# Attention bodies on smaller tiles: three single score banks, an output bank per four heads and half the queries, gates in the weights

## The chip, the cores and the metric

One core of a Trainium2 chip. It has a tensor engine (PE, its weight loads shown apart as PEld), a vector engine (DVE), a scalar engine (ACT), a general engine (POOL) and a sync engine (SP) that here only issues DMAs; each works through a queue of its own, and the queues meet at semaphores. Matmuls write to PSUM, eight banks of 128 x 512 floats, and the other engines read them there. The metric is the time on the device in microseconds, lower is better. TensorE is granted one of two clocks, 1.2 or 2.4 GHz; the profile gives the mean as a share of the faster one (0.5 to 1.00).

## The reference, cut to what matters

Two sequences (b) of 1024 tokens with 256 channels pass through one cross attention block, a DiT block, a second block with windowed and top-k attention, and a mixture of experts. There are five attentions, all with 16 heads of 16 channels:

```python
x0: x = x + attn(ada_ln(x), ctx 77 keys) @ Wp + bp
s1: x = x + gate_a * (attn(q, k, v of x, 1024 keys) @ W_proj + b_proj)
x1: x = x + attn(ln(x), ctx 77 keys) @ W_cproj + b_cproj
w2: x = x + g_msa * (attn in shifted windows of 128 keys @ w_so + b_so)
t2: x = x + g_mca * (attn over the 16 best of 77 keys @ w_co + b_co)
attn = softmax(q @ k.T / sqrt(16)) @ v        # per head
```

The row maximum is taken off the scores ahead of the exponential, as jax's softmax does. After x1 and t2 an MLP follows (m1, m2), at the end the mixture.

## The kernel before, in words

Every engine has its own hand-written program over the same schedule, and the order within each queue is fixed as written. For each call (an attention of one batch; ten in all, in the order x0, s1, x1, w2, t2, twice each) PE runs the body, the transposes of the next but one layer's input, the next call's projections, and this call's output projection (`post`). An s1 body works like this:

- **First pass.** Scores are computed once with queries on the partitions, only for the row maxima. `first_pass` (L661) issues one 128 x 512 matmul, DVE takes the maximum (`maxima`, L1353, one 128 x 512 reduce per head, 128 queries and 512 keys), 16 maxima are turned into rows (`turn`, L696, copied on DVE at L1372), and SP writes them with two DMAs (L1835) as an additional row of q. The first two head pairs (`wide`, L681, L1365) use 1024-wide reduces and run ahead of all scores; the others are side tasks, packed some 2.2 to a step into the steps of the group ahead.
- **Steps.** A step is two heads with 512 queries against 128 keys: two matmuls (`scores`, L730) into a slot of two banks, one exponential of 128 x 1024 on ACT (L1067). There are 128 steps in an s1 body, in four groups of four heads and all queries, and 16 in the others. The scores of step i wait for the exponential of step i-2, since they alternate between slots 0 and 1.
- **Values.** After each second step, `values` multiplies eight tiles of exponentials by v into slot 2 (L758, L753 in windows), which holds four heads and all queries in two banks.
- **Normalise and pack.** At the end of a group DVE turns slot 2 (L1420), takes reciprocals (L1423), multiplies (L1424) and turns back (L1435, in w2 L1432), which are four 1024-wide steps; SP copies the 16 rows of each of four heads into `ht` (`pack`, L1844). Values of the next group wait for the turn, since there is only the one output slot.

Slot 3 holds the first pass and the turns, as one slot of two banks in the other attentions and as two halves of one bank in s1; ahead of the steps and outside the bodies the four slots go round. `post` (L525, weights `wa`) waits for all four packs, and in s1, w2 and t2 its `update` multiplies the result by the gate on DVE (L1470) ahead of adding it to x (L1472). The top-k attention t2 has its own first pass in which DVE looks for the 16 best of the keys.

## Time and profile before

| | |
|---|---|
| median of 3 runs | 1977.64 us (1959.4 to 1978.5) |
| profiled execution | 1976.14 us, its span 1974.3 us |
| mean granted clock | 0.759 |
| PE, DVE, ACT, POOL busy | 75%, 62%, 35%, 22% of the span |
| s1 bodies | 223.6 to 492.7 and 525.4 to 803.3 us |
| x bodies (4), w2 (2), t2 (2) | about 47, 51 and 117 us each |

The page prints one execution. Its busy lines are means over the whole span, so the stage windows tell more: each gives a stretch of time with the busy time of each engine and the granted clock in it. The wait tables say which engine stood still for which; a reader should look at the time between two equal instructions (the pace of a step) rather than at one engine's share.

### The profile page before, as it was taken

Reading aid. Unit: us, or ns where it says so; the run is one execution under the profiler, and the core shown is the slowest. Engines: PE = TensorE matmul, PEld = TensorE weight load, DVE = VectorE, ACT = ScalarE, POOL = GpSimd, SP = SyncE. Lnnn points to the kernel's source line nnn. Section 1 sums busy time; section 2 is a strip of 40 time slices with the busy share of each in tenths; the row PEclk is TensorE's granted clock in tenths of the full one; section 3 lists DMA queues with packets and bytes.
Section 4 is the critical chain, followed back from the end, with each engine's and each line's share of the span. In section 5 each row is a group of like instructions: output and inputs, shape, how many; then the busy total and the mean of one; then the engine's idle time right before and its main releaser. Section 6 shows DMA issues by size and latency. Waiting matters only on the chain. (4 is left out here: it accounts for less than half of the span.)

```text
span 1974.3 us, 25134 instructions
## 1 busy us (share of the span) xinstructions
PE 1476.6 (75%) x9073; PEld 709.3 (36%) x9073; DVE 1214.5 (62%) x3159; ACT 683.9 (35%) x820; POOL 441.8 (22%) x366
## 2 busy tenths in 40 slices
PE   5668878988878888675889566445345989799997
PEld 4233511111311111322456344223223466555665
DVE  5555686673686664455553656798798866534443
ACT  1324034458125447432444223233133112243331
POOL 3412043000030000053210443375474530000000
PEclk9566676589856579856799586756655999889998
DMA  5432401000500000313102462301301400000000
GB/s 184 117 65 47 106 16 38 1 6 7 112 1 1 6 6 6 78 38 60 44 1 47 86 147 37 72 1 17 59 1 22 136 30 1 12 1 11 11 6 16
DMA packets 51709, 81.69 MB, mean 41 GB/s; under 512 B 14973, under 2 KB 24963, under 8 KB 51331
## 3 DMA queue, kind: packets, MB, share of 16 engines
q1 hardware_dynamic: 37762, 55.08, 12.1%
q10 hardware_dynamic: 10272, 13.47, 4.0%
q0 software_dynamic: 3552, 11.54, 2.0%
q8 instruction: 73, 1.20, 0.3%
q14 instruction: 50, 0.40, 0.1%
HBM read 52.05 MB, written 17.25 MB: 35 GB/s over the span
## 5 line engine op out<-in xcount | busy, mean ns | idle before, releaser
L1067 ACT ACTIVATE area<-psum 128x1024 f32<-128x1024 f32 (+1 forms) x352 | 351.0, 1022 | 504.0 <-PE psum L730 443.8
L1353 DVE TENSOR_REDUCE mhalves<-psum 128x1 f16<-128x512 f32 x384 | 246.0, 688 | 118.8 <-PE psum L661 112.1
L758 PE MATMUL psum<-area,vs 128*32 128x512 f32 (+1 forms) x1408 | 268.5, 850 | 59.8 <-DVE area L1420 58.6
L1691 POOL TENSOR_SCALAR vare<-mv 128x8 f32<-128x8 f32 x16 | 3.9, 246 | 1124.6 <-DVE mv L1302 1124.6
L730 PE MATMUL psum<-qs,ks 49*128 49x512 f16 (+1 forms) x640 | 205.4, 512 | 10.7 <-DMA qs<-mt 4.8
L661 PE MATMUL psum<-ks,qs 48*128 48x512 f16 x384 | 169.7, 510 | 52.9 <-DVE mhalves L1353 52.3
L525 PE MATMUL psum<-ht,wm 128*128 128x512 f16 x576 | 129.2, 385 | 14.2 <-ACT area L1091 8.2
L661 PEld LDWEIGHTS psum<-ks,qs 48*128 48x128 f16 x384 | 31.8, 98 | 283.9 <-DVE mhalves L1353 204.7
L525 PE MATMUL psum<-wm,area 128*128 128x256 f16 (+1 forms) x904 | 114.0, 288 | 8.0 <-DVE area L1601 2.4
L669 PE MATMUL psum<-ks,qs 48*128 48x77 f16 (+1 forms) x1024 | 55.1, 259 | 86.0 <-DVE m L1353 28.0
L716 PE MATMUL psum<-identf,vs 128*77 128x128 f32 x256 | 56.8, 395 | 78.5 <-POOL vs L1744 58.5
L1353 DVE TENSOR_REDUCE m<-psum 128x8 f16<-128x616 f32 (+1 forms) x96 | 88.0, 937 | 42.1 <-PE psum L669 41.2
L1420 DVE STREAM_TRANSPOSE area<-psum 128x1024 f32<-128x1024 f32 x40 | 49.9, 1247 | 99.5 <-PE psum L758 94.0
L525 PE MATMUL psum<-wa,ht 128*128 128x256 f32 (+1 forms) x512 | 97.8, 352 | 11.4 <-DMA ht<-onorm 10.5
L525 PE MATMUL psum<-ht,wa 128*128 128x512 f16 x336 | 84.5, 416 | 28.0 <-issue 27.6
L525 PEld LDWEIGHTS psum<-wm,area 128*128 128x128 f16 (+1 forms) x904 | 96.2, 107 | 23.0 <-issue 4.4
L1275 DVE SCALAR_TENSOR_TENSOR area<-psum,cols,area 128x1024 f16<-128x1024 f32 (+1 forms) x34 | 37.9, 1123 | 101.7 <-ACT area L981 101.7
L525 PEld LDWEIGHTS psum<-wa,ht 128*128 128x128 f32 (+1 forms) x512 | 82.5, 163 | 26.0 <-issue 12.1
L525 PE MATMUL psum<-ks,area 128*128 128x256 f16 x672 | 82.7, 281 | 11.7 <-issue 6.7
L525 PEld LDWEIGHTS psum<-ht,wm 128*128 128x128 f16 x576 | 56.5, 99 | 85.6 <-ACT area L1091 10.2
L1579 DVE TENSOR_TENSOR area<-onorm,area 128x512 f16<-128x512 f32 x56 | 38.8, 693 | 74.2 <-ACT area L1137 74.2
L525 PE MATMUL psum<-ht,ks 128*128 128x512 f16 x336 | 83.4, 385 | 0.0
(207 smaller groups left out, 2379.0 us busy)
## 6 DMA issues: line engine op xcount, KB each, us to landing
scratch<-area SPq DMA_DIRECT2D x28, 512.0 KB, 5.6
ht<-onorm SPq DMA_DIRECT2D x160, 64.0 KB, 2.3
qs<-scratch SPq DMA_DIRECT2D x60, 128.0 KB, 4.3
qs<-scratch ACTq DMA_DIRECT2D x60, 128.0 KB, 4.4
ks<-scratch SPq DMA_DIRECT2D x24, 128.0 KB, 4.2
ks<-scratch ACTq DMA_DIRECT2D x24, 128.0 KB, 6.8
stage<-in_L_xcond_w_m_dram POOLq DMA_DIRECT2D x12, 256.0 KB, 3.6
stage<-in_L_xcond_e_w_dram POOLq DMA_DIRECT2D x12, 256.0 KB, 3.1
```

The lines of the kernel that those rows point to most:

```text
L525: mm = pe.matmul(dst, lhs, rhs, start=(i == 0), stop=(i == len(pairs) - 1))
L661: mm = pe.matmul(sl[k][:, 0:512], qs[rows(j, KS), p, t * P:(t + 1) * P], ks[rows(j, KS), p, n * 512:(n + 1) * 512], start=True, stop=True)
L669: mm = pe.matmul(sl[k][:, j * 512 + q * nk:j * 512 + (q + 1) * nk], qs[rows(j, KS), p, t * P:(t + 1) * P], ks[rows(j, KS), p, lo:lo + nk], ...
L716: mm = pe.transpose(sl[k][0:S, j * 512 + q * P:j * 512 + (q + 1) * P], src[:, j, q, :], identf[:, :])
L730: mm = pe.matmul(sl[k][0:nk, j * 512:(j + 1) * 512], ks[rows(j, KS + 1), p, lo:lo + nk], qs[rows(j, KS + 1), p, n * 512:(n + 1) * 512], st ...
L758: mm = pe.matmul(sl[2][32 * r:32 * r + 32, n * 512:(n + 1) * 512], vs[0:nk, vt, h, :], e[0:nk, :], start=(kt == 0), stop=(kind != "self" o ...
L1067: act.activation(pr[0:nk, n % RP, :], src[0:nk, :], ACT.Exp, scale=SCALE).then_inc(free(("s", a, b, i)), 1)
L1275: dve.scalar_tensor_tensor(out=st[:, j % 2, 1, 0:n], in0=src[:, 0:n], scalar=cols[:, col:col + 1], in1=st[:, j % 2, 0, 0:n], op0=ALU.add, ...
L1353: dve.tensor_reduce(dst, v, AX.X, ALU.max, negate=True).then_inc(free(("p1", a, b, p, u)), 1)
L1420: dve.transpose(turned, sl[2]).then_inc(sem("free2"), 1)
L1579: dve.tensor_tensor(hid3[:, 1, ch, :], hid32[:, ch % 2, :], hid3[:, 0, ch, :], ALU.subtract).then_inc(sem("low"), mark("low", "moe", b, r, ...
L1691: pool.tensor_scalar(vare[:], mv[:, :, 1], LN_EPS[i], None, ALU.add).then_inc(sem("vare"), mark("vare", i, b))
```

## The change

- A **unit** is now a head pair and one half of the queries (`UNITS`, 16 of them), and a group is two units: four heads and half the queries. There are eight groups in a body in place of four, and as many steps as before.
- **Scores** go to three single banks in turn (banks 0 to 2). A step takes two banks, one for each head, and both waits stand ahead of its first matmul. The exponentials are 128 x 512, two per step, in a ring of 14 buffers.
- **Output** goes to one bank (bank 3). The normalise chain is half as wide and runs twice as often, its result goes to one of two halves of `onorm`, and each group is packed by DMAs of 512 columns: 32 of them per body in place of 16, and 48 in w2, where the shift by 64 cuts half of them in two.
- **First pass.** Slots 2 and 3, both of two banks, are used in turn for it. In s1 a task is two matmuls (both heads of the pair at once) and one reduce of 2 x 512 to two maxima; there are 128 tasks per body, 22 ahead of the steps and then one per step, with none in the last 22. The 1024-wide `wide` form is gone. Turns are for a unit (8 x 128 in place of 16 x 128), 16 per body in place of 8, with two DMAs each.
- **Gates.** POOL multiplies the output weights of s1, w2 and t2 by the gate into `wog`, once per call, in its part of the layer norm; `post` uses that and the multiply on DVE goes. Each half of `post` waits only for the packs of its half of the queries, except in w2. ACT waits for the packs, not only for `on`, ahead of an MLP.
- The DMA scratch is 8192 bytes.

```diff
-MP = 4
-RP = 7
+MP = 8
+RE = 14
...
+UNITS = [(4 * c + 2 * gg + r, n) for c in range(CC) for n in range(2) for gg in range(2) for r in range(2)]
+NG = len(UNITS) // 2
...
-    return [(2 * g + r, n, k) for g in range(H // GH) for k in range(nk) for n in range(2) for r in range(2)]
+    return [(2 * g + r, kt) for g in range(NG) for kt in range(nk) for r in range(2)]
...
+        return [(t, n) for t in range(4) for n in range(2)]
+    return [None]
...
+    parts = len(first_pass_units(kind))
+    per = len(steps_of(kind)) // NG
+    tasks = [("p1", u, x) for u in range(len(UNITS)) for x in range(parts)]
+    lead = {"self": 22, "top": 4}.get(kind, 6)
+    start, ahead = tasks[:lead], [[] for _ in range(per * NG)]
+    for i, t in enumerate(tasks[lead:]):
+        ahead[i].append(t)
+    if kind != "top":
+        after = 2 if kind == "self" else 1
+        for u in range(len(UNITS)):
+            i = (u + 1) * parts - 1 + after - lead
+            if i < 0:
+                start.insert(start.index(("p1", u, parts - 1)) + 1 + after if i < -1 else len(start), ("t", u))
+            else:
+                ahead[i].append(("t", u))
...
+        pr = area[:, 0:RE * 512].rearrange("p (r n) -> p r n", r=RE)
+        turned = area[:, 7168:7680]
+        onh = onorm[:].rearrange("p (r n) -> p r n", r=2)
...
-        sl = [psum[:, k, :] for k in range(4)] + [psum[:, 3, 512:1024]]
+        sl = [psum[:, k, :] for k in range(4)] + [psum[:, k // 2, k % 2 * 512:k % 2 * 512 + 512] for k in range(4)]
+        SB, OB = 4, 7
+        shared = {0: (4, 5), 1: (6, 7), 4: (0,), 5: (0,), 6: (1,), 7: (1,)}
...
+            for other in shared.get(k, ()):
+                m = seen.get(("opened", other), 0)
+                if m > seen.get(("waited", k, other), 0):
+                    seen[("waited", k, other)] = m
+                    pe.wait_ge(sem(f"free{other}"), m)
...
-                        k = open_slot(pe, ("p1", a, b, p, u), "half")
-                        j, t, n = units[u]
-                        mm = pe.matmul(sl[k][:, 0:512], qs[rows(j, KS), p, t * P:(t + 1) * P],
-                                       ks[rows(j, KS), p, n * 512:(n + 1) * 512], start=True, stop=True)
+                        q, kh = units[x]
+                        t = 4 * n + q
+                        for j in range(2):
+                            mm = pe.matmul(sl[k][:, j * 512:(j + 1) * 512], qs[rows(j, KS), p, t * P:(t + 1) * P],
+                                           ks[rows(j, KS), p, kh * 512:(kh + 1) * 512], start=True, stop=True)
...
-                def wide_pass(p, u):
...
+                def scores(i, u, kt):
+
+                    p, n = UNITS[u]
+                    sub = 2 * step_no[(a, b, i)]
+                    k = [open_slot(pe, ("s", a, b, i, j), SB + (sub + j) % 3) for j in range(2)]
...
-                            mm = pe.matmul(sl[k][0:nk, j * 512:(j + 1) * 512], ks[rows(j, KS + 1), p, lo:lo + nk],
-                                           qs[rows(j, KS + 1), p, n * 512:(n + 1) * 512], start=True, stop=True)
-                    mm.then_inc(sem(f"full{k}"), 1)
+                            pe.matmul(sl[k[j]][0:nk, :], ks[rows(j, KS + 1), p, lo:lo + nk],
+                                      qs[rows(j, KS + 1), p, n * 512:(n + 1) * 512], start=True, stop=True).then_inc(sem(f"full{k[j]}"), 1)
...
+                    g, (p, n) = u // 2, UNITS[u]
+                    if kt == 0:
+                        open_slot(pe, ("o", a, b, g), OB, signals=False)
+                    for r in range(GH):
+                        emptied(pe, ("s", a, b, i + r // 2, r % 2))
...
-                wo = att_views(a)[2]
+                wo = att_views(a)[2] if ATT[a]["gate"] is None else wog[:, b]
                 pe.wait_ge(sem("ld_" + a), at("ld_" + a, "all"))
+                if ATT[a]["gate"] is not None:
+                    pe.wait_ge(sem("wog"), at("wog", a, b))
                 for g in range(2):
-                    pe.wait_ge(sem(f"pack{g}"), at(f"pack{g}", a, b, H // GH - 2 + g))
-                for g in range(2):
+                    for r in range(2):
+                        pe.wait_ge(sem(f"pack{r}"), at(f"pack{r}", a, b, (6 if ATT[a]["kind"] == "win" else 4 + 2 * g) + r))
...
+                    for j in range(2):
+                        n = 2 * step_no[(a, b, i)] + j
+                        if n >= RE:
+                            act.wait_ge(sem("pv"), (n - RE) // 4 + 1)
+                        filled(act, ("s", a, b, i, j))
+                        src = sl[SB + n % 3]
+                        f = dict(func=ACT.Identity) if kind == "top" else dict(func=ACT.Exp, scale=SCALE)
+                        act.activation(pr[0:nk, n % RE, :], src[0:nk, :], **f).then_inc(free(("s", a, b, i, j)), 1)
...
-                        act.wait_ge(sem("on"), at("on", *dve_done, H // GH - 1))
+                        for g in (NG - 2, NG - 1):
+                            act.wait_ge(sem(f"pack{g % 2}"), at(f"pack{g % 2}", *dve_done, g))
...
+                        dst, v = mhalves[:, u % 2, kh, :, q:q + 1], src
...
-                        dve.transpose(onorm[:], turned).then_inc(sem("on"), mark("on", a, b, g))
...
+                    if gn >= 2:
+                        dve.wait_ge(sem(f"pack{gn % 2}"), at(f"pack{gn % 2}", *group_key(gn - 2)))
+                    dve.transpose(onh[:, gn % 2], turned).then_inc(sem("on"), mark("on", a, b, g))
...
-                    update(a, b, g, ATT[a]["gate"])
+                    update(a, b, g, None)
...
+                if s in ATT and d["gate"] is not None:
+                    pool.wait_ge(sem("ld_" + s), at("ld_" + s, "all"))
+                    gated = [c for c in ATT_CALLS if ATT[c[0]]["gate"] is not None and c in calls]
+                    k = gated.index((s, b))
+                    if k >= B:
+                        filled(pool, ("post", *gated[k - B], 1))
+                    pool.tensor_tensor(wog[:, b], att_views(s)[2], gates[:, d["gate"], b, :].unsqueeze(1).to_broadcast([P, CC, C]), ALU.mult
+                                       ).then_inc(sem("wog"), mark("wog", s, b))
+                    pool.wait_ge(sem("wog"), at("wog", s, b))
...
+                                sp.dma_start(qs[64 * j + ROWM:64 * j + ROWM + 1, p, n * 512:(n + 1) * 512].rearrange("o (t n) -> o t n", t=4),
+                                             mt[4 * j:4 * j + 4, u % MP, :]
+                                             ).then_inc(sem(f"mrow{u % MP}"), mark(f"mrow{u % MP}", a, b, u, by=16))
...
+                        for to, lo, m in shifted(kind, n):
+                            sp.dma_start(ht[D * (h % 8):D * (h % 8) + D, b, h // 8, to:to + m], onh[32 * j:32 * j + D, gn % 2, lo:lo + m]
+                                         ).then_inc(sem(f"pack{gn % 2}"), mark(f"pack{gn % 2}", a, b, g, by=16))
...
+        nc = _bacc.Bacc("TRN2", target_bir_lowering=False, num_devices=1, dynamic_dma_scratch_size=8192)
```

PE's queue in the s1 body, in a group's later steps with first-pass work, before (L730 scores, L661 first pass, L758 values; free0 and free1 are the two score slots, free3 and free4 the halves of slot 3):

```order
L661 MATMUL psum<-ks,qs 128x512 [waits free3]
L730 MATMUL psum<-qs,ks 128x512 [waits free0]
L730 MATMUL psum<-qs,ks 128x512
L661 MATMUL psum<-ks,qs 128x512 [waits free4]
L661 MATMUL psum<-ks,qs 128x512 [waits free3]
L730 MATMUL psum<-qs,ks 128x512 [waits free1]
L730 MATMUL psum<-qs,ks 128x512
L661 MATMUL psum<-ks,qs 128x512 [waits free4]
L758 MATMUL psum<-area,vs 32x512 [waits free1,free0,free2]
```

and at the same place of the change (L723 scores, L669 first pass, L749 values; free4 to free6 are the three score banks, free2 and free3 the two slots of the first pass):

```order
L723 MATMUL psum<-qs,ks 128x512 [waits free5,free4]
L723 MATMUL psum<-qs,ks 128x512
L669 MATMUL psum<-ks,qs 128x512 [waits free2]
L669 MATMUL psum<-ks,qs 128x512
L749 MATMUL psum<-area,vs 32x512 [waits free6,free4,free5]
L749 MATMUL psum<-area,vs 32x512 x3
L723 MATMUL psum<-qs,ks 128x512 [waits free4,free6]
L723 MATMUL psum<-qs,ks 128x512
L669 MATMUL psum<-ks,qs 128x512 [waits free3]
L669 MATMUL psum<-ks,qs 128x512
L723 MATMUL psum<-qs,ks 128x512 [waits free6,free5]
L723 MATMUL psum<-qs,ks 128x512
```

Each step's scores now wait for two releases, of which the second is that of the first head of the step just ahead; a step has one first-pass pair between its scores and the next.

SP's queue in the x1 body of batch 1, from its sixth turn, before (`qs<-mt` are rows of maxima, `ht<-onorm` the packs):

```order
L1835 DMA qs<-mt 1x8x128 [waits free4]
L1835 DMA qs<-mt 1x8x128
L1835 DMA qs<-mt 1x8x128 [waits free3]
L1835 DMA qs<-mt 1x8x128
L1844 DMA ht<-onorm 16x1024 [waits on]
L1844 DMA ht<-onorm 16x1024 x3
L1835 DMA qs<-mt 1x8x128 [waits free4]
L1835 DMA qs<-mt 1x8x128
L1844 DMA ht<-onorm 16x1024 [waits on]
L1844 DMA ht<-onorm 16x1024 x3
```

and in the change, from its ninth turn:

```order
L1816 DMA qs<-mt 1x4x128 [waits free3]
L1816 DMA qs<-mt 1x4x128
L1816 DMA qs<-mt 1x4x128 [waits free3]
L1816 DMA qs<-mt 1x4x128
L1828 DMA ht<-onorm 16x512 [waits on]
L1828 DMA ht<-onorm 16x512 x3
L1816 DMA qs<-mt 1x4x128 [waits free3]
L1816 DMA qs<-mt 1x4x128
L1816 DMA qs<-mt 1x4x128 [waits free3]
L1816 DMA qs<-mt 1x4x128
L1828 DMA ht<-onorm 16x512 [waits on]
L1828 DMA ht<-onorm 16x512 x3
```

The rows of maxima are half as long and there are twice as many; from the tenth turn on every two turns are followed by a pack of four DMAs.

## Rows read from the trace of the kernel before

**Rows 1.** Page: granted clock in 40 slices of the span, tenths of full speed.

```profile
PEclk9566676589856579856799586756655999889998
```

**Rows 2.** Windows: length, busy us (x instructions) per engine, clock, DMA share, GB/s.

```profile
223.60:492.70 269.10, 223.25 (x1034) 38.69 (x1034) 175.43 (x267) 127.50 (x128) 38.78 (x39) 0.72 0.05 13
525.40:803.30 277.90, 231.58 (x1033) 39.14 (x1034) 177.63 (x268) 127.82 (x128) 16.20 (x11) 0.69 0.06 11
...
568.00:766.00 198.00, 168.66 (x758) 27.38 (x760) 133.56 (x224) 94.55 (x94) 16.20 (x11) 0.68 0.02 3
457.00:492.70 35.70, 31.07 (x222) 6.40 (x223) 3.76 (x6) 33.36 (x36) 0.00 (x0) 1.00 0.05 9
826.30:873.00 46.70, 31.29 (x232) 8.61 (x232) 28.85 (x52) 15.99 (x16) 24.72 (x23) 0.51 0.28 60
1091.10:1142.20 51.10, 30.04 (x520) 21.62 (x520) 34.27 (x53) 17.23 (x17) 27.86 (x27) 0.57 0.42 80
1259.90:1376.70 116.80, 45.01 (x321) 28.17 (x322) 109.66 (x802) 36.02 (x48) 78.84 (x52) 0.56 0.08 13
```

**Rows 3.** Waits of 267 to 457: engine, line, releaser, total, times, longest.

```profile
PEld psum L661 <- DVE mhalves L1353: 103.1, 126, 3.8
ACT area L1067 <- PE psum L730: 98.1, 80, 3.7
```

**Rows 4.** Lines of 267 to 457: xcount, busy, mean ns, idle before.

```profile
L1353 DVE TENSOR_REDUCE mhalves<-psum 128x1 f16<-128x512 f32 x192 | 122.8, 688 | 57.5 <-PE psum L661 54.4
```

**Rows 5.** PE timeline at half clock: start, us, instructions, [idle before].

```profile
343.42 1.03 PE L730 MATMUL psum<-qs,ks 49*128 49x512 f16 x2
...
345.41 0.61 PE L661 MATMUL psum<-ks,qs 48*128 48x512 f16 x1
345.94 1.94 PE L758 MATMUL psum<-area,vs 128*32 128x512 f32 x8
347.81 0.61 PE L661 MATMUL psum<-ks,qs 48*128 48x512 f16 x2
```

**Rows 6.** PE timeline at full clock, same stage.

```profile
286.47 0.39 PE L661 MATMUL psum<-ks,qs 48*128 48x512 f16 x1
...
287.78 0.39 PE L661 MATMUL psum<-ks,qs 48*128 48x512 f16 x1
```

**Rows 7.** ACT timeline: half clock (first and last of 8), then the tail.

```profile
344.55 1.02 ACT L1067 ACTIVATE area<-psum 128x1024 f32<-128x1024 f32 x1 [3.10 <-PE psum L730]
...
360.70 1.02 ACT L1067 ACTIVATE area<-psum 128x1024 f32<-128x1024 f32 x1 [0.37 <-PE psum L730]
...
469.62 5.74 ACT L1067 ACTIVATE area<-psum 128x1024 f32<-128x1024 f32 x6
```

**Rows 8.** Lines of the whole run, each shape apart; last, DVE timeline.

```profile
L758 PE MATMUL psum<-area,vs 77*32 77x512 f32 x384 | 89.3, 1037 | 52.2 <-DVE area L1420 52.2
...
L525 PE MATMUL psum<-wa,ht 128*128 128x256 f32 x320 | 76.7, 399 | 11.4 <-DMA ht<-onorm 10.5 <-DVE area L1275 0.8
...
L1420 DVE STREAM_TRANSPOSE area<-psum 128x1024 f32<-128x1024 f32 x40 | 49.9, 1247 | 99.5 <-PE psum L758 94.0 <-PE psum L753 5.0
...
L1424 DVE TENSOR_TENSOR area<-area,rec 128x512 f32<-128x512 f32 x40 | 36.3, 907 | 1.4
...
L1470 DVE TENSOR_TENSOR onorm<-psum,gates 128x1024 f32<-128x1024 f32 x20 | 24.5, 1223 | 46.2 <-PE psum L525 45.7
...
L1041 ACT ACTIVATE ks<-psum 128x616 f32<-128x616 f32 x32 | 21.3, 672 | 26.3 <-issue 24.8 <-DVE ks L1399 1.4
...
230.02 10.27 DVE L1365 TENSOR_REDUCE m<-psum 128x1 f16<-128x1024 f32 x9
```

**Rows 9.** SP queue by line: issue ns min/median/max.

```profile
L1835 SPq DMA_DIRECT2D qs<-mt x128: 620/629/975, 57.2 to 1225.6; - x128
...
L1844 SPq DMA_DIRECT2D ht<-onorm x160: 507/589/1475, 87.6 to 1525.2; - x160
```

**Rows 10.** PE timeline of the x1 body of batch 0: its first scores.

```profile
835.43 0.65 PE L730 MATMUL psum<-qs,ks 49*77 49x512 f16 x2
```

More of the change, by code:

```diff
@@ L62 @@
 ATT_ORDER = ["x0", "s1", "x1", "w2", "t2"]
+ATT_CALLS = [(name, b) for name in ATT_ORDER for b in range(B)]
 MLP = {
@@ L211, in build @@
     marks = marks or {}
-    seen, count, ring, half = {}, {}, [0], [0]
+    seen, count, ring, inside = {}, {}, [0, 1, 2, 3], [False]
     sched = schedule(stop)
@@ L322, in build, with group_key, shifted @@
                 step_no[(a, b, i)] = len(step_no)
[L323 removed]
+            for g in range(NG):
                 group_no[(a, b, g)] = len(group_no)
[L328 to L343 removed]
+        def group_key(n):
+            return next(k for k, v in group_no.items() if v == n)
+        def shifted(kind, n):
+            if kind != "win":
+                return [(n * 512, 0, 512)]
+            return [(SHIFT, 0, 512)] if n == 0 else [(512 + SHIFT, 0, 512 - SHIFT), (0, 512 - SHIFT, SHIFT)]
+        def open_slot(pe, key, k=None, signals=True):
+            if k is None:
+                k = next(r for r in ring if r >= 2 or not inside[0])
+                ring.remove(k)
+                ring.append(k)
             n = seen.get(("opened", k), 0)
@@ L763, in attn @@
                 start, ahead = side_plan(kind)
-                side(start, None)
+                inside[0] = True
+                side(start)
                 steps = steps_of(kind)
-                for i, (p, n, kt) in enumerate(steps):
-                    scores(i, p, n, kt)
+                for i, (u, kt) in enumerate(steps):
+                    scores(i, u, kt)
                     side(ahead[i][:1])
@@ L1440, in attn @@
                 steps = steps_of(kind)
-                per = len(steps) // (H // GH)
-                for i, (p, j, kt) in enumerate(steps):
+                per = len(steps) // NG
+                for i in range(len(steps)):
                     side(ahead[i])
-                    if i > GH and i % per in (2, 3):
-                        normalize(p // 2 - 1, i - i % per - 1, i % per - 2)
-                for part in range(2):
-                    normalize(H // GH - 1, len(steps) - 1, part)
-            def group_key(n):
-                return next(k for k, v in group_no.items() if v == n)
+                    if i >= per + 2 and (i - 2) % per == 0:
+                        normalize((i - 2) // per - 1)
+                for g in range(NG):
+                    if (g + 1) * per + 2 >= len(steps):
+                        normalize(g)
             added = []
@@ L1847, in attn @@
                 side(start)
                 steps = steps_of(kind)
-                per = len(steps) // (H // GH)
-                for i, (p, j, kt) in enumerate(steps):
+                per = len(steps) // NG
+                for i in range(len(steps)):
                     side(ahead[i])
-                    if i > GH and i % per == 2:
-                        pack(p // 2 - 1)
-                pack(H // GH - 1)
+                    if i >= per + 2 and (i - 2) % per == 0:
+                        pack((i - 2) // per - 1)
@@ L1856, in _ @@
+                for g in range(NG):
+                    if (g + 1) * per + 2 >= len(steps):
+                        pack(g)
             names = [s[1] for s in sched if s[0] == "attn"] + [s[1] for s in sched if s[0] == "down"]
```

334 lines of the change are left out of this document (121 added, 213 removed).

## The prediction

> **What bounds the kernel now.** I read the page's slices first, then the windows by stage, then waits and timelines inside the longest stage. The granted clock changes between 0.5 and 0.9 from slice to slice and is full only late [rows 1]: much of the run is at 1.2 GHz. The windows show where the time lies: the two s1 bodies take 269.1 and 277.9 us, 28% of the span, an x body 46.7, w2 51.1, t2 116.8 [rows 2]. In the long middle of an s1 body, where first pass and steps run together, no engine is full: PE 168.7 of 198 us, DVE 133.6, ACT 94.6, at a clock of 0.68 [rows 2]. The waits say why. PE's loads for the first pass stand 103.1 us for DVE's reduces, ACT stands 98.1 us for scores [rows 3], and DVE, busy 122.8 us with reduces of 688 ns, stands 57.5 us, nearly all for PE [rows 4]. That is a ring of three engines through small PSUM slots: each waits for the next in turn. At half clock eight exponentials start in 16.15 us (344.55 to 360.70), 2.31 us a step [rows 7]. Only in the last quarter, without first-pass work, is the clock 1.00: 35.7 us, ACT busy 33.4 of them, so ACT sets the pace there [rows 2], at 5.74/6 = 0.96 us a step [rows 7]. t2 is DVE's: 109.7 of 116.8 us [rows 2].
>
> **The change, part by part.**
>
> *s1, scores.* Scores of a step now wait for the first exponential of the step just ahead, no longer of the one before that. The chain from scores to scores is one matmul time, since the two heads run side by side (0.60 us at half clock, 0.39 at full, by the first-pass matmuls of the same shape [rows 5, 6]), 0.10 to the exponential (scores of 343.42 end at 344.45, ACT starts at 344.55 [rows 5, 7]), one exponential of 128 x 512, and back to PE 0.06, an estimate somewhat below that 0.10. That operation is not in the trace: half of 1.02 is 0.51, a 128 x 616 one takes 0.672 [rows 7, 8]. The line through 616 and 1024 columns gives 0.59, which I take. So 1.35 us at half, 1.14 at full clock.
>
> *s1, two steps.* A matmul and the values behind it take 2.40 us at half clock (345.41 to 347.81 [rows 5]) and 1.31 at full (286.47 to 287.78 [rows 6]). Two steps then take 1.35 + 0.40 for the further matmul of a first-pass pair (two take 0.61 to their end [rows 5], and the next starts ahead of that) + 2.40 = 4.15 us at half clock, **2.1 a step**, against 2.31 now; the bounds are 2.0 (exponential 0.51, pair hidden) and 2.3 (as now). At full clock PE and ACT need 1.14 + 0.22 (0.40 by 1.31/2.40) + 1.31 = 2.67, 1.34 a step. DVE decides there: a reduce of 2 x 512 is 128 x 1024, 10.27/9 = 1.14 us [rows 8], one per step, and with the turns and normalisations between 1.38, so **1.4 a step**. Per body DVE's reduces cost 128 x 1.14 = 146 us, against 32 x 1.14 + 192 x 0.688 = 169 now.
>
> *s1, the sum.* What share of the time is at full clock? The middle of the second body has a mean of 0.68, which between 0.5 and 1.0 is 36% of the time at full clock [rows 2]; I take that again. The stretches that lift the clock now are those without first-pass work at a group's end; the change spreads one task to each step and has no such stretch until the last 22 steps, while output changes hands seven times rather than three. Then 1/(0.36/1.4 + 0.64/2.1) = 1.78 us, 106 steps 189 us. The last 22 steps take 3.75/2 = 1.87 at half, 1.23 at full clock, 35 us mixed. The lead: 22 reduces of 1.14 and 4 us for the first turns, 29. Seven changes of the output bank and the turns 6, the last normalise 3. Together 262 us, **-7 and -16, -23 for both**. With a share of 0.2 it is +3, with 0.6 about -52.
>
> *Normalise.* A chain is 1.247 + 0.35 + 0.907 + 1.24 = 3.75 us now [rows 8]. Halved in width I take 0.72 + 0.18 + 0.6 + 0.72 = 2.25 (below it half of 3.75, above it no less than now). Eight are 18 us where four were 15: 3 more on DVE per body, hidden where DVE waits for PE, and not in t2.
>
> *x bodies.* Of the lead to the first scores, 9.1 us (826.3 to 835.43 [rows 2, 10]), eight reduces with their turns are in the way; six are now: a quarter, -2.3. The last normalise is 1.5 shorter, and PE's values stood 52.2 us over six bodies for the turn of the output slot [rows 8], 2.2 us at each of 24 hand-overs, of which the shorter turn saves some 0.3 three or four times. Together -5 each, **-20** (bounds 0 and -30). w2 shares that but has four more packs a group in half its groups: -2.5 each, **-5**.
>
> *t2.* +3.2 on DVE for the normalise, -2.45 for two gate multiplies of 1.22 [rows 8], **+2** for both.
>
> *Gates and posts.* The multiply goes from DVE to POOL, 12 times 1.22 us [rows 8]. It is on the path only where DVE's next body starts right after: -2.4 and -2. Posts stood 10.5 us for packs [rows 8]; half of `post` now needs only groups long packed, except that the second half keeps the last: -7.5. **-11** (0 to -15). POOL's added products lie beside other work, since POOL is busy for 38.8 and 16.2 us of the two s1 bodies and 27.9 of w2's 51.1 [rows 2]; without that cover they cost some 1.2 us a call.
>
> *The sum* -23 - 20 - 5 + 2 - 11 = -57, from the profiled execution's 1976.1: **1919 us**. That run lies 1.5 us below the median of those shown.
>
> *A queue that is moved.* SP issues a row of maxima in 0.629 us, a pack in 0.589 [rows 9]. The Trainium skill ("DMA: Bandwidth & Descriptors", section "Issuing engines are not separate DMA queues") says that the time to initiate a DMA is usually small relative to the DMA itself; by that, twice as many issues would cost nothing, the sum stays at 1919 and rival C below falls away. The rows are against it for 2 KB: there are now 32 and 32 issues in an x body, 20.1 + 18.8 = 39 us of its 46.7, with 48 packs in w2 some 48 of 51.1. I count it at nothing in the sum, since 39 is below what the body needs, and as a rival.
>
> **The rivals.**
>
> *A, full clock through s1.* With 1.4 a step the middle is 148 us, the last steps 27, with lead, changes and end 38 more: 213 us, -121 for both, and -34 elsewhere: **1821**. For it: PE's work per time rises with every wait that goes, and the last quarter now is at 1.00 [rows 2]. Against it: that quarter has PE busy 31.1 of 35.7 us [rows 2], and the new chain has PE wait for ACT in each step.
>
> *B, half clock through s1, slower than now.* The place is the wait of scores on the exponential just ahead: PE stands some 0.75 us in every step, filled only by a first-pass pair of 0.4, and never gets the even run of matmuls ahead of which the clock rises now. Then a middle of 2.1 to 2.2 a step is 223 to 233, the last 22 steps at 1.87 are 41, with 38 more 302 to 312 us a body: +57 to +77, less 34: **1999 to 2019**, 2009. It decides if under a tenth of the middle is at full clock: at a tenth, 2.0 a step, an s1 body is 290 us, +33 for both, which the -34 elsewhere just pays for. The rows for it: 2.31 a step now where the clock is at half, with ACT waiting 98.1 us [rows 3, 7]; against it: PE's idle share in the middle falls, if anything. The Trainium skill ("TensorE: Matmul & The Clock Gate", section "A second HAM failure mode: psum-queue depth-cycling") describes a kernel of 512-column matmuls that cycles through PSUM banks, whose short idle gaps make the clock go up and down. By that rule A would not come, and the time is the forecast's or B's; the trace agrees so far that the middle, with its waits on banks, is between the levels (0.68) and the quarter without them at 1.00 [rows 2].
>
> *C, SP sets the pace of x and w2.* A row of maxima must land before its scores. With a tenth between issues the 39 us are 43, and they can begin only when the first turn is done, some 3 us into the body (a third of its lead): 46 of 46.7, and 53 + 3 = 56 in w2. The x bodies gain nothing and w2 loses 5 each, 35 us more than the forecast: **1954**. For it: 39 of 46.7 us [rows 2, 9]; against it: the issues need no engine but SP, and the median is under the body's need.
>
> **How the numbers follow.** Forecast 0.48, its own range 1875 to 1950 (clock share 0.6 to 0.2, and the bounds of the small terms). A 0.16, B 0.17, C 0.13, anything else 0.06. The range takes in all of C, most of the lower half of B and the upper half of A: **1820 to 2010**. About 1% (20 us) is what a measurement tells from no change. Faster by more: nearly all of the forecast, A, half of C: 0.68. Within: the forecast's upper end, half of C, a little of B: 0.16. Slower: B: 0.16.
>
> **What would show it.** Reduces of 128 x 1024 at 1.14 and exponentials of 128 x 512 near 0.59; in the s1 middle a granted clock near 0.68 with 1.78 a step (A: 1.00 and 1.4, B: 0.52 and 2.1); PE waiting for ACT rather than DVE ahead of scores; the gate multiply gone from DVE ahead of the lead; x bodies near 42 us. If SP's issues follow each other without idle time in the x bodies, C holds. The prediction is wrong if the step costs at a given clock are not 2.1 and 1.4, or if the clock's share leaves 0.2 to 0.6.

## The result and the profile after

The changed kernel takes 1873.99 us (median of 4, 1858.94 to 1874.9), 0.950 of the kernel before (95% interval 0.942 to 0.957; its median beside these runs 1970.4). The forecast was 1919, with a range of 1820 to 2010: the direction and the range held, and the gain was 96 us where 57 were forecast (those from a run of 1976.1). The profiled execution took 1874.9 us, its span is 1873.0, 101.3 less than before.

The page of the changed kernel, the span, the busy line and the granted clock in 40 slices, to be read beside [rows 1]:

```profile
span 1873.0 us, 27130 instructions
...
PE 1367.9 (73%) x9137; PEld 705.7 (38%) x9137; DVE 1225.1 (65%) x3203; ACT 717.9 (38%) x1204; POOL 451.9 (24%) x372
...
PEclk9565769999689977567995767567557998799998
```

A slice is 46.8 us; the two s1 bodies lie in slices 5 to 10 and 11 to 16, and now show 9 in slices 7 to 10 and 8 and 9 in 12 to 14. The windows say the same. In order: both s1 bodies, their middles (steps with first-pass work), their ends, the x1 body of batch 1, w2 of batch 1, t2 of batch 0. The columns are those of [rows 2].

```profile
222.20:448.00 225.80, 160.23 (x1042) 32.44 (x1042) 177.94 (x205) 138.93 (x256) 40.05 (x40) 0.87 0.06 16
480.40:710.10 229.70, 166.58 (x1041) 32.59 (x1042) 173.82 (x205) 138.94 (x256) 16.23 (x11) 0.83 0.08 14
248.40:416.60 168.20, 125.49 (x851) 25.09 (x851) 149.62 (x173) 114.12 (x211) 40.05 (x40) 0.91 0.07 20
506.20:670.50 164.30, 123.40 (x851) 24.84 (x847) 146.05 (x173) 114.07 (x211) 16.23 (x11) 0.92 0.03 6
416.60:448.00 31.40, 22.27 (x150) 4.80 (x151) 3.74 (x8) 24.81 (x46) 0.00 (x0) 0.95 0.02 6
670.50:710.10 39.60, 30.48 (x152) 5.17 (x151) 3.79 (x8) 24.87 (x46) 0.00 (x0) 0.66 0.02 4
806.40:850.60 44.20, 33.89 (x240) 10.38 (x240) 32.67 (x76) 17.24 (x32) 17.23 (x12) 0.50 0.21 40
1081.10:1136.30 55.20, 32.58 (x528) 21.76 (x528) 40.42 (x77) 17.37 (x32) 18.26 (x13) 0.60 0.29 53
1164.10:1282.40 118.30, 49.81 (x321) 30.90 (x322) 110.09 (x804) 37.51 (x64) 79.85 (x53) 0.57 0.08 15
```

From these and the same stretches of before, the change of each stage beside its term of the prediction:

| stage | before, us | after, us | change | forecast |
|---|---|---|---|---|
| s1 | 269.1 + 277.9 | 225.7 + 229.7 | -91.6 | -23 |
| x (4 bodies) | 188.1 | 184.0 | -4.1 | -20 |
| w2 | 102.9 | 111.8 | +8.9 | -5 |
| t2 | 234.8 | 237.2 | +2.4 | +2 |
| all else | 901.5 | 884.7 | -16.8 | -11 |

Nearly the whole gain is s1's, at four times its forecast; the rest nearly cancels. Counting scores matmuls in the stretches at either clock gives, for the s1 middles:

| | share of time at full clock | us a step at full | at half |
|---|---|---|---|
| before | 0.41, 0.35 | 1.76, 1.75 | 2.34, 2.37 |
| after | 0.81, 0.84 | 1.50, 1.47 | 2.12, 2.21 |
| forecast | 0.36 | 1.4 | 2.1 |

The waits of the s1 middle after (248.4 to 416.6), to be read beside [rows 3, 4]:

```profile
ACT area L1058 <- PE psum L723: 97.0, 65, 48.5
...
PE psum L723 <- ACT area L1058: 22.7, 40, 0.6
...
DVE mhalves L1348 <- PE psum L669: 15.4, 33, 1.6
PEld psum L669 <- DVE mhalves L1348: 12.7, 15, 1.5
```

The first pass no longer stops: PE's loads wait 12.7 us for DVE's reduces where they waited 103.1, DVE 15.4 us for PE where it waited 54.4. Of ACT's 97.0 us, 48.5 are one wait that began ahead of the first scores; inside the middle it stands 48.5 where it stood 98.1. The wait of scores for the exponential just ahead is there (22.7 us, and more in waits without a named releaser). PE at full clock in the middle of s1, beside [rows 6]:

```profile
330.42 0.39 PE L723 MATMUL psum<-qs,ks 49*128 49x512 f16 x2
330.64 0.38 PE L669 MATMUL psum<-ks,qs 48*128 48x512 f16 x2
331.60 0.39 PE L723 MATMUL psum<-qs,ks 49*128 49x512 f16 x2 [0.57 <-issue]
331.81 0.39 PE L669 MATMUL psum<-ks,qs 48*128 48x512 f16 x2
332.14 1.06 PE L749 MATMUL psum<-area,vs 128*32 128x512 f32 x8
333.13 0.39 PE L723 MATMUL psum<-qs,ks 49*128 49x512 f16 x2
```

From 330.42 to 333.13 are two steps, 2.71 us. The durations of the new forms, by the page's costliest lines and then by lines of the whole run with each shape apart:

```profile
L1058 ACT ACTIVATE area<-psum 128x512 f32<-128x512 f32 (+1 forms) x768 | 417.6, 593 | 421.5 <-PE psum L723 304.1
L1348 DVE TENSOR_REDUCE mhalves<-psum 128x2 f16<-128x1024 f32 x256 | 304.6, 1221 | 35.3 <-PE psum L669 33.2
```

```profile
L749 PE MATMUL psum<-area,vs 77*32 77x512 f32 x384 | 89.9, 1029 | 78.4 <-DVE area L1402 78.4
...
L1402 DVE STREAM_TRANSPOSE area<-psum 128x512 f32<-128x512 f32 x80 | 56.5, 706 | 86.8 <-PE psum L749 85.7
```

The exponential takes 0.593 us and the turn 0.706, as estimated, the reduce 1.221 instead of 1.14. PE's values in the x and t2 bodies wait 78.4 us for the turn of the output bank, where it was 52.2 [rows 8]: shorter each time, but with twice as many turns.

### The profile page after: what moved, and what is told of

It reads as the page before. It is cut to its first block and busy times, and to the rows that moved or that the text cites. A ratio compares the mean times of both kernels' runs of the same rounds, so it can differ in the third digit from the quotient of the medians.

```text
span 1873.0 us, 27130 instructions
## 1 busy us (share of the span) xinstructions
PE 1367.9 (73%) x9137; PEld 705.7 (38%) x9137; DVE 1225.1 (65%) x3203; ACT 717.9 (38%) x1204; POOL 451.9 (24%) x372
## 5 line engine op out<-in xcount | busy, mean ns | idle before, releaser
L1058 ACT ACTIVATE area<-psum 128x512 f32<-128x512 f32 (+1 forms) x768 | 417.6, 593 | 421.5 <-PE psum L723 304.1
L1348 DVE TENSOR_REDUCE mhalves<-psum 128x2 f16<-128x1024 f32 x256 | 304.6, 1221 | 35.3 <-PE psum L669 33.2
L749 PE MATMUL psum<-area,vs 128*32 128x512 f32 (+1 forms) x1408 | 243.7, 774 | 87.3 <-DVE area L1402 87.3
L723 PE MATMUL psum<-qs,ks 49*128 49x512 f16 (+1 forms) x640 | 150.2, 461 | 93.7 <-ACT area L1058 66.8
L723 PEld LDWEIGHTS psum<-qs,ks 49*128 49x128 f16 (+1 forms) x640 | 38.6, 102 | 291.0 <-issue 274.5
L669 PE MATMUL psum<-ks,qs 48*128 48x512 f16 x512 | 113.4, 438 | 44.9 <-DVE mhalves L1348 43.3
L1402 DVE STREAM_TRANSPOSE area<-psum 128x512 f32<-128x512 f32 x80 | 56.5, 706 | 86.8 <-PE psum L749 85.7
L707 PE MATMUL psum<-identf,vs 128*77 128x128 f32 x256 | 62.0, 423 | 56.0 <-ACT area L1058 34.5
L749 PEld LDWEIGHTS psum<-area,vs 128*32 128x32 f32 (+1 forms) x1408 | 30.9, 119 | 165.1 <-DVE area L1402 108.5
L1132 ACT ACTIVATE onorm<-psum,wm 128x512 f32<-128x512 f32 x56 | 38.5, 688 | 112.4 <-PE psum L530 112.4
```

Of the source, the lines that this page charges most:

```text
L669: mm = pe.matmul(sl[k][:, j * 512:(j + 1) * 512], qs[rows(j, KS), p, t * P:(t + 1) * P], ks[rows(j, KS), p, kh * 512:(kh + 1) * 512], star ...
L707: mm = pe.transpose(sl[k[j]][0:S, q * P:(q + 1) * P], src[:, j, q, :], identf[:, :])
L723: pe.matmul(sl[k[j]][0:nk, :], ks[rows(j, KS + 1), p, lo:lo + nk], qs[rows(j, KS + 1), p, n * 512:(n + 1) * 512], start=True, stop=True).t ...
L749: mm = pe.matmul(sl[OB][32 * r:32 * r + 32, :], vs[0:nk, vt, h, :], e[0:nk, :], start=(kt == 0), stop=(kind != "self" or kt == TB - 1), ti ...
L1058: act.activation(pr[0:nk, n % RE, :], src[0:nk, :], **f).then_inc(free(("s", a, b, i, j)), 1)
L1132: act.activation(hid32[:, ch % 2, :], src[:, n * 512:(n + 1) * 512], **f).then_inc(sem("silu"), mark("silu", "moe", b, r, ch))
```

## The experiments

The theory after the result: the new form of the first pass (a pair of matmuls, one reduce, two slots of two banks) is what shortens the s1 step and what keeps the clock up. Rivals: the single score banks and split exponentials do it; PE is merely kept busier; or the forecast's small terms were mis-sized. All runs but e1 start from the changed kernel. The table of the s1 middles stands behind e7.

**e1, the clock through added work.** The kernel before, each single first-pass matmul of s1 twice:

```diff
-                        mm = pe.matmul(sl[k][:, 0:512], ...)
+                        for _ in range(2):
+                            mm = pe.matmul(sl[k][:, 0:512], ...)
```

> The kernel before, with each single first-pass matmul of s1 issued twice into the same bank (the second result is the one used). Theory 1: the s1 gain of the change is the clock; TensorE, kept busier, is granted full clock for longer, and a step at full clock (1.76 us before) is shorter than one at half (2.35). Then the middle of the s1 bodies goes from 0.35 to 0.41 of its time at full clock to over 0.8, and in spite of 384 added matmuls the time falls or stays: 1930 to 1975 us. Rival: the steps' own waits decide and the clock only follows; then 2.1 added matmuls of 0.2 to 0.4 us a step lengthen the ring of PE and DVE: 2000 to 2050 us, clock unchanged.

Measured: 2027.6 us, 1.035 of before (1.027 to 1.043). The share of full clock stayed at 0.40 and 0.46, a step took 1.90 to 1.98 us at full and about 3.0 at half clock. More work for PE, put on DVE's way, does not raise the clock; the rival's figures came.

**e2, the first pass in its old form.** Single matmuls and 512-wide reduces, two tasks a step:

```diff
-        return [(t, n) for t in range(4) for n in range(2)]
+        return [(t, n, j) for t in range(4) for n in range(2) for j in range(2)]
...
-        ahead[i].append(t)
+        ahead[i // 2].append(t)
...
-                        for j in range(2):
-                            mm = pe.matmul(sl[k][:, j * 512:(j + 1) * 512], ...)
+                        mm = pe.matmul(sl[k][:, 0:512], ...)
```

> The changed kernel with the first pass of s1 as before in form: one matmul of one head per task, one reduce of 128x512, 256 tasks per body, two per step instead of one pair. All else of the change stays. Theory 1: the pair of matmuls with one reduce per step is what holds the clock up. Then the share of full clock in the s1 middle falls from 0.82 to under 0.5, a body takes 255 to 270 us instead of 228, and the run 1930 to 1960 us. Rival: the single score banks and the split exponentials hold it up. Then the share stays over 0.75, DVE pays 2 x 0.69 instead of 1.22 per step, a body takes 240 to 248, the run 1895 to 1915 us.

Measured: 1981 to 2048 us in four runs, more than either theory expected. The lowest is the profiled one, with a mean clock of 0.764; the others had 0.736, 0.721 and 0.716 and took 2018 to 2048. One program thus ranges over 67 us with the clock that it is granted. A step takes 1.83 to 1.88 us at full clock. Even the lowest run is not below the kernel before (median 1970.7 beside it): with the first pass in its old form, in two banks, the change gains nothing.

**e3, only the reduce split.** The pair stays, DVE reads it with two instructions:

```diff
-                        dst, v = mhalves[:, u % 2, kh, :, q:q + 1], src
+                        dve.tensor_reduce(mhalves[:, u % 2, kh, 0, q:q + 1], src[:, 0], AX.X, ALU.max, negate=True)
+                        dst, v = mhalves[:, u % 2, kh, 1, q:q + 1], src[:, 1]
```

> The changed kernel with only the reduce of a first-pass pair split into two of 128x512; the matmuls stay a pair. If DVE sets the pace of the s1 middle at full clock (DVE was busy 149.6 of 168.2 us), 0.16 us per step are added: 106 x 0.16 = 17 us and 3 in the lead, +20 per body, 1900 to 1915 us. If the chain of PE and ACT sets it, under 5 us per body, 1870 to 1885 us. A fall of the clock would show that a longer wait for DVE is enough to lose it: 1930 us and more.

Measured: 1888.4 us, 0.963 (0.956 to 0.970), share 0.86 and 0.83, 1.52 and 1.49 us a step. The middles are 168.8 and 168.6 us, 0.6 and 4.3 longer, and the bodies 235.8 and 236.8, since both ends ran mostly at half clock (39.5 and 40.8 us at 0.66 and 0.62). The two short reduces cost far less than the 0.16 us expected, DVE being busy 155.1 us in place of 149.6 (0.05 a step), so this says little of a slower DVE; it does say that one reduce in place of two is not what keeps the clock.

**e6, single matmuls through all four banks**, and **e7, the pair through one slot.** These part the two halves of the form, how far PE can run ahead and the pair as such. The line that matters in e6 (on top of e2) and in e7:

```diff
 # e6
-                    k = open_slot(pe, ("p1", a, b, u, x))
+                    k = open_slot(pe, ("p1", a, b, u, x), "bank" if kind == "self" else None)   # banks 4 to 7 in turn
 # e7
-                    k = open_slot(pe, ("p1", a, b, u, x))
+                    k = open_slot(pe, ("p1", a, b, u, x), 2 if kind == "self" else None)
```

> As e2 (one matmul, one 128x512 reduce per task, two tasks per step), but the tasks go through all four banks of the first pass in turn, where e2 left half of each two-bank slot empty. Theory 1a: what counts is how far PE can run ahead of DVE, four banks in place of two; the pair as such is of no matter. Then full clock over 0.75 of the s1 middle, bodies 235 to 245 us as with the split reduce (e3), the run 1885 to 1910 us. Theory 1b: the pair counts, since two matmuls side by side and one hand-over per step leave fewer waits. Then close to e2: share under 0.6, bodies 265 to 290, run 1970 to 2040 us.

> The changed kernel with its pairs and its one reduce per step, but all pairs of s1 through one slot of two banks (the other slot for the turns alone), so that PE cannot start a pair before DVE has read the one before. Theory 1a (depth): share of full clock under 0.5, a step at full clock about 1.8 us, bodies 265 to 290, run 1960 to 2040 us. Theory 1b (the pair): share over 0.7, a step at full clock 1.6, bodies 235 to 245, run 1885 to 1910 us.

Measured: e6 1928.1 us (1898 to 1943). Its profile is that of its longest run, 1943.1 us with a mean clock of 0.760; the lowest took 1898.4 at 0.786, inside the range of theory 1a. e7 took 2048.0 us, 1.043 of before (1.027 to 1.059), above the range of either theory. The waits of the first s1 middle of e2, then of e7:

```profile
PEld psum L669 <- DVE mhalves L1348: 106.2, 140, 3.4
...
DVE mhalves L1348 <- PE psum L669: 49.2, 58, 1.7
```

```profile
PEld psum L669 <- DVE mhalves L1348: 67.6, 78, 4.1
DVE mhalves L1348 <- PE psum L669: 66.3, 99, 1.6
```

PE waits for DVE and DVE for PE again, as before the change. Together, each from its one profiled run:

| kernel | first pass in s1 | share at full clock | us a step at full | middles, us |
|---|---|---|---|---|
| e7 | pair, one slot | 0.57, 0.40 | 1.86, 1.88 | 220, 232 |
| e2 | single, two banks | 0.62, 0.41 | 1.83, 1.88 | 208, 222 |
| e6 | single, four banks | 0.50, 0.49 | 1.60, 1.60 | 198, 198 |
| e3 | pair, four banks, two reduces | 0.86, 0.83 | 1.52, 1.49 | 169, 169 |
| the change | pair, four banks | 0.81, 0.84 | 1.50, 1.47 | 168, 164 |

At full clock, room for PE to run ahead of DVE is worth a quarter of a microsecond a step (e2 to e6) or more (e7 to the change), and the pair another 0.1. That the pair brings the clock as well is not shown. In these profiles only kernels with both have a share over 0.7, but e6's lowest run is 44.7 us shorter than the profiled one. If that lies in s1 alone, an estimate, its bodies took 238 us in the mean, where the profile has 267 and 254 and e3 has 236 and 237.

What e6's profile does show is where the clock falls in its middles. A stretch at full clock, the one behind it, and the last values of PE ahead of the fall:

```profile
324.60:345.10 20.50, 15.90 (x113) 3.34 (x108) 18.42 (x33) 15.20 (x28) 0.00 (x0) 1.00 0.01 2
345.10:351.90 6.80, 6.39 (x30) 0.93 (x22) 4.51 (x9) 2.31 (x5) 0.00 (x0) 0.50 0.09 20
```

```profile
344.60 1.51 PE L753 MATMUL psum<-area,vs 128*32 128x512 f32 x8 [1.45 <-DVE area L1407]
```

At a group's end PE stood 1.45 us for DVE's turn of the output bank, and the clock fell; the same comes at 317.8, 372.4 and 399.7, with waits of 1.44. For reduces PE hardly waits in e6 (its matmuls 2.8 us in the first middle, its loads 2.6). In the change the waits for the turn are 0.71 to 0.93 us at the twelve group ends of both middles, and the clock fell behind two of them, at 338.2 and 662.5. One at which it stayed:

```profile
360.68 1.07 PE L749 MATMUL psum<-area,vs 128*32 128x512 f32 x8 [0.72 <-DVE area L1402]
```

That this wait is what loses the clock is not shown; no run changes it alone. It is the four banks that need the rest of the change: score and output banks shrank from six to four.

**e10, added work in a wait.** One more matmul a step in s1 and x, overwritten at once, between the two waits of the scores:

```diff
+                    k = [open_slot(pe, ("s", a, b, i, 0), SB + sub % 3)]
+                    pe.matmul(sl[k[0]][0:nk, :], ks[rows(0, KS), ...], qs[rows(0, KS), ...], start=True, stop=True)
+                    k.append(open_slot(pe, ("s", a, b, i, 1), SB + (sub + 1) % 3))
```

> The changed kernel with one more matmul per step in s1 and the x attentions, whose result is overwritten at once: it goes to the first score bank of the next step, which is free already, between the two waits, where PE stands for the exponential of the step just ahead. In e1 the added matmuls stood on the way to DVE; here they stand in a wait. Theory: the clock is granted by how PE is kept busy, so the x bodies (share of full clock 0.00 to 0.03) and the ends of the s1 bodies (0.31 and 0.89) come to full clock; x bodies fall from 44 and 48 us by 3 to 8, the s1 ends to 30 us: 1840 to 1860 us. Rival: at half clock the added 0.4 us does not fit into the wait, the x bodies and the s1 steps at half clock become 0.1 to 0.4 us per step longer and the share stays: 1880 to 1920 us.

Measured: 1895.0 us, 0.967 (0.959 to 0.976), 21 more than the change. The x1 body of batch 1 with it, to be read beside the same body of the change (44.20 us, in the windows above):

```profile
824.10:873.80 49.70, 40.10 (x256) 12.38 (x256) 35.90 (x76) 17.21 (x32) 16.92 (x12) 0.50 0.20 35
```

PE is busier (40.1 of 49.7 us, 33.9 of 44.2 in the change) and stays at half clock. There, and in the time of the run, the rival's figures came. In s1 the outcome is open: the shares of the middles are 0.82 and 0.90 and both ends are at 1.00, as the theory had it, but the second end came to full clock in e9 as well, which leaves s1 as it is in the change (the second ends of e10 and of e9):

```profile
694.70:726.50 31.80, 25.63 (x174) 5.39 (x172) 3.79 (x8) 24.88 (x46) 0.00 (x0) 1.00 0.02 5
```

```profile
677.60:707.90 30.30, 20.85 (x150) 4.48 (x150) 3.73 (x8) 24.82 (x46) 0.00 (x0) 1.00 0.02 5
```

PE's mean busy share does not tell the clock in s1 either: before, a stretch at full clock after which it fell (the next row) had PE busy 16.16 of 20.50 us, 0.79; the change keeps it over 75 us with 0.74.

```profile
274.40:294.90 20.50, 16.16 (x100) 3.15 (x99) 17.18 (x29) 12.29 (x12) 14.80 (x14) 1.00 0.13 39
294.90:325.60 30.70, 28.61 (x109) 4.08 (x105) 18.50 (x29) 12.40 (x13) 17.23 (x21) 0.50 0.19 52
```

```profile
341.60:416.60 75.00, 55.66 (x421) 11.81 (x422) 68.53 (x75) 55.51 (x103) 0.00 (x0) 1.00 0.03 6
```

**e8, the wait of the second head alone.** In s1 and x each score matmul has its own wait:

```diff
                         for j in range(2):
+                            k.append(open_slot(pe, ("s", a, b, i, j), SB + (sub + j) % 3))
                             pe.matmul(sl[k[j]][0:nk, :], ...)
```

> The changed kernel with the second of the two waits of a step's scores put ahead of the second matmul in s1 and the x attentions (w2 and t2 unchanged), so that the first head's scores no longer wait for the exponential of the step just ahead. Rival B named that wait as what the new banks cost. If it sets the pace, the x bodies (PE and ACT alternate there at half clock, 3.9 us per two steps at the end) fall by 3 to 6 us each and s1 by 5 to 15 a body: 1825 to 1855 us. If PE, in order, only stands one matmul later, and the two heads lose their overlap, nothing or a loss: 1870 to 1890 us.

Measured: 1864.3 us (1859.6 to 1866.6), 0.950 (0.942 to 0.958), not told apart from the change. A step at half clock takes 1.99 and 2.10 us, not 2.12 and 2.21, but 2.19 and 2.12 in e11, which has the same waits: no gain a step that is clear of the spread. Both s1 ends take 29.2 us, at full clock; the one at full clock in e9, with the waits of the change, takes 30.3. The x bodies are the same to 0.2 us: against the theory, the wait does not set their pace. That the two heads lose as much overlap as the wait gives back would explain it, but is not shown.

**e4, one DMA for two rows of maxima**, and **e9, w2's packs without the short pieces**, for rival C:

```diff
 # e4
-                            for j in range(2):
-                                sp.dma_start(qs[64 * j + ROWM:64 * j + ROWM + 1, ...], mt[4 * j:4 * j + 4, u % MP, :])
+                            sp.dma_start(qs[ROWM:64 + ROWM + 1:64, ...], mt[0:8, u % MP, :])
 # e9
-                        for to, lo, m in shifted(kind, n):
+                        for to, lo, m in shifted(kind, n)[:1]:
```

> The changed kernel with one DMA for the rows of maxima of both heads in place of two: 16 issues of SP less per body. Rival C of the prediction (SP paces the x and w2 bodies: in the x1 body of batch 1 its issues follow each other without idle time from 824 to 849 us): 16 x 0.62 = 10 us of issues go per body, x bodies become 3 to 5 us shorter, w2 4 to 6, the run 1845 to 1858 us. If DVE or the half clock paces them, under 1 us per body, 1870 to 1876 us.

> The changed kernel without the 64-column pieces of w2's packs (16 DMAs per w2 body; those columns of the output are left unwritten). DVE stood 7.3 us in a w2 body for packs ahead of its second turn. If SP's 48 packs are what made w2 longer (rival C, in w2 alone), a w2 body falls from 55 to 56 us to 50 to 52, as long as before, and the run by 8 to 10 us, 1863 to 1867. If the first pass or the half clock sets w2, under 1 us per body: 1871 to 1876 us.

Measured: e4 1872.8 us (1863.8 to 1878.1): the x1 body of batch 1 is 44.1 us as before it, though the first scores come 2 us earlier. In the change SP issues there almost without a gap from 826.5 us to the end of the body, and did not set the pace. e9, which leaves the 64 columns of the short pieces unwritten, took 1861.8 us (1856.9 to 1868.6): the w2 bodies are 52.3 us each, where the change has 56.5 and 55.2. DVE's wait for packs in w2 of batch 1, in the change and then in e9:

```profile
DVE onorm L1409 <- DMA ht<-onorm: 7.1, 3, 5.3
```

```profile
DVE onorm L1409 <- DMA ht<-onorm: 0.3, 1, 0.3
```

So rival C holds in w2, where 48 packs follow each other, and not in x. Whether the issues or the DMAs themselves were too many, e9 does not tell, since it takes both away.

**e5, the gates on DVE again.**

```diff
-                    update(a, b, g, None)
+                    update(a, b, g, ATT[a]["gate"])   # src *= gate, then x += src
```

> The changed kernel with the gates of s1, w2 and t2 multiplied by DVE again, on the result of post (in place in PSUM), and POOL's product of the weights gone. The prediction had 4.4 us for it at the two calls where DVE's next body starts right after, with 12 x 1.22 = 14.6 us as the most. If the update stands on the path at all 12: 1885 to 1890 us; if at the two calls only, 1877 to 1880; if POOL's product was itself waited for, below 1870.

Measured: 1876.8 us (1868.9 to 1893.7), 0.958 (0.946 to 0.969): not told apart from the change. By stages of the profiled runs, w2 and t2 were 6.9 us longer and the time between bodies 2.3, but both s1 ends happened to be at full clock (30.5 us each). The size of the effect stays open.

**e11, a better version,** e8's wait and 32 packs in w2 with post reading the windows' order, and **e12, the change again** on the same chip:

```diff
-            return [(SHIFT, 0, 512)] if n == 0 else [(512 + SHIFT, 0, 512 - SHIFT), (0, 512 - SHIFT, SHIFT)]
+            return [(n * 512, 0, 512)]
...
-                        lo = (g * 4 + t) * P
+                        lo = (g * 4 + t) * P - (SHIFT if ATT[a]["kind"] == "win" else 0)   # lo < 0: two halves of 64 rows
```

> The changed kernel with the split wait of e8 and w2's packs in 32 DMAs: ht keeps w2's result in the order of the windows, and post reads it shifted by 64, its first tile in two halves. From e8 -10 us (1864.3 against 1874.0, not of one chip), from e9 -7 (w2 bodies 52.3 instead of 56.5 and 55.3); both together 1853 to 1860 us. If e8's difference was chance, 1864 to 1868.

> The changed kernel once more, beside the version above on the same chip: 1859 to 1875 us, with s1 ends of 30 or 39.5 us as the clock falls.

Measured: 1851.6 us (1845.8 to 1858.9, six runs) against 1875.5 (1868.5 to 1879.1, six runs); the ranges do not touch. Ratios to before are 0.952 (0.945 to 0.959) and 0.963 (0.956 to 0.970). In the profiled run of e11 the s1 bodies were 217.6 and 218.1 us and w2 52.3 each, in that of e12 228.3 and 229.7, and 56.9 and 54.7. The 24 us are shown; what the wait is worth of them is not, since w2 accounts for 7 and the second s1 end again ran at 0.66 in e12 and at 1.00 in e11. In e12 the shares of the s1 middles are 0.73 and 0.84, in the change's first profile 0.81 and 0.84: a share moves from run to run here too.

## Why the prediction was right or wrong, point by point

- **The total came partly by luck.** s1 gained 69 us more than forecast, x and w2 together 30 less; by the prediction's own sign (a share of the clock outside 0.2 to 0.6) its account of s1 was wrong.
- **The step costs held.** At full clock 1.50 and 1.47 us (forecast 1.4), at half 2.12 and 2.21 (2.1). The two-step chain was 2.71 us against 2.67 worked out. Of the 0.1 more at full clock a reduce of 1.221 instead of 1.14 is most, DVE being busy 68.53 of 75 us there: the 1.14 came from a row in which reduces follow each other without a pause, 9 in 10.27 us.
- **The step that failed is the share of the clock.** "I take that again" (0.36) came out at 0.81 and 0.84. The reason given, that stretches without first-pass work lift the clock and would go, misread the trace of before. There the first-pass matmuls alone (L661), in two stretches of the first middle at full clock (columns: PE, PEld, clock, DMA share, GB/s):

```profile
274.40:294.90 20.50, 9.05 (x27) 2.08 (x27) 1.00 0.13 39
421.20:456.00 34.80, 15.36 (x45) 3.56 (x45) 1.00 0.00 1
```

The clock was at 1.00 with a first-pass matmul every 0.8 us, and not "only in the last quarter". With 0.36 and the measured step costs a middle would be 106/(0.36/1.49 + 0.64/2.16) = 197 us; it was 168 and 164, so the clock is worth some 30 us a body. e2 and e7 lose it by undoing the form of the first pass, e6 in its profiled run. Why the form keeps the clock stays open: more matmuls did not raise it (e1; e10 in the x bodies), PE's mean busy share does not tell it, and the wait for the turn at a group's end, behind which it falls in e6, was not changed by itself.
- **Rival A was the nearest for s1** (213 us a body, measured 226 and 230), with a chance of 0.16. What it held against itself, that the new chain has PE wait for ACT, is there (22.7 us in a middle), and the clock was up all the same.
- **Rival B did not come.** The wait it names exists, 22.7 us in a middle; e8 and e11 give it no price a step. What the Trainium skill says of a kernel that cycles through PSUM banks ("TensorE: Matmul & The Clock Gate", section "A second HAM failure mode: psum-queue depth-cycling"), that short idle gaps between groups of matmuls make the clock oscillate, was drawn on for B. Here a stretch of 75 us stayed at 1.00 with PE idle for 19.3 us of it, in gaps of about 0.6 us in every second step or so, so the trace differs from it for this kernel.
- **x bodies**, -20 forecast, -4.1 measured. The leads shrank by 1 to 3 us as said. The hand-overs did not: the output bank changes hands seven times rather than three, and values stood 78.4 us for turns where they stood 52.2. The prediction took a gain of 0.3 per hand-over and did not count the four more, and from the first scores to the last first-pass matmul the bodies grew by 1 to 5 us. The bodies of batch 1 became 3.3 and 2.7 us shorter, those of batch 0 0.6 and 1.3 longer; why they differ is open.
- **w2**, -5 forecast, +8.9 measured: the added packs, as rival C had it; e9 gives 7.2 of it back. The sum had costed them at nothing, since 48 us of issues were below 51.1. They come in bursts, and the normalise waits for them. The Trainium skill says that the time to initiate a DMA is usually small relative to the DMA itself ("DMA: Bandwidth & Descriptors", section "Issuing engines are not separate DMA queues"). For these packs it is not: one takes 0.589 us to issue and 1.9 to land. Issues cost nothing in the x bodies all the same (e4).
- **t2** as forecast. **Gates and posts**, -16.8 for all between the bodies: -5.9 from x1 to w2 and -8.4 behind t2, the stretches that begin with the two MLPs; the 10.5 us of pack waits fit there, without an experiment on them. e5 puts 2.3 us of what lies between the bodies down to the gates, in one run.
- **Sums.** Worked out again, a share of 0.6 gives -59 us for s1, not -52; the gates and posts add up to -11.9, not -11; the line through the two exponentials gives 0.58, not 0.59. The forecast itself moves by under 2 us. POOL's product, put at some 1.2 us a call from no row, took 1.351.
- The chances: faster by over 1% had 0.68.

## What to carry to other kernels

Where two engines wait for each other through PSUM, make that ring deeper first: with two banks a step took 1.83 to 1.88 us at full clock, with four 1.60, with pairs in four 1.50 and 1.47, and taking the banks from the scores cost less than it gave. The time of a stage at each of two clocks could be worked out to some 6 per cent, but its share at full clock could not be carried over from the kernel before, so both ends belong into the range. Halving a tile doubles its hand-overs and DMAs; count those where they come in bursts and something waits (w2's packs, the x bodies' output bank).

## What the runs showed of the hardware

One program (e2) ran from 1981 to 2048 us with a mean granted clock of 0.764 down to 0.716. The end of the second s1 body took 39.6 us at 0.66 in the change and 30.3 us at 1.00 in e9, with the same program for s1. In one run of e6 the clock fell at four group ends in a row, each time after PE had stood 1.4 us for DVE. Matmuls added to PE's waits in the x bodies (e10) left them at 0.50 with PE busy 40.10 of 49.70 us.
